# Two V tiles projected behind the mean's projection, fifteen kept on chip for later stores

## The edit

The last two V tiles (62 and 63, those of the block LAST_Q) are no longer projected ahead of x's and the mean's projection. Tile 62 and two passes of tile 63 follow the mean's projection, the third pass of tile 63 follows the turn of the normalised x. Their context block has a fourth place in CS. Tiles 49 to 57 are evicted into WF[:, 1] instead of the ring, and tiles 58 to 63 into the ring; these fifteen are stored by SyncE's queue, after WA[:, 0:6144] (query, key and value weights) has landed. WA is loaded in two parts, the output projection's 1 MB after the last tile. Expert 1's weights wait until the nine tiles in WF[:, 1] are stored.

```diff
@@ -68,6 +68,20 @@
         if self.passed.get(name, 0) < value:
             self.passed[name] = value
             self.e.wait_ge(self.sems[name], value)
+
+
+KEPT = range(2 * NST - 15, 2 * NST - 6)
+LAST_Q = NST - 1
+
+
+def ring_place(r):
+
+    return r if r < KEPT.start else r - len(KEPT)
+
+
+def cs_place(q):
+
+    return 3 if q == LAST_Q else q % 3
 
 
 def pair_v(n):
@@ -139,7 +153,7 @@
         W0 = sb("W0", [P, 4096], over=life)
         AR = sb("AR", [P, 12288], over=life)
         early = ExitStack()
-        CS = sb("CS", [P, 3, 2, NC, GT], F32R, early)
+        CS = sb("CS", [P, 4, 2, NC, GT], F32R, early)
         early.close()
         WA = sb("WA", [P, 8192], over=life)
         life.close()
@@ -184,6 +198,11 @@
 
         wraw = WF[:, 0].rearrange("p m f -> p (m f)")[:, 0:2048]
         VR = RAW[:, :, :].rearrange("p r f -> p (r f)").rearrange("p (r n) -> p r n", r=6)
+        VKEPT = WF[:, 1].rearrange("p m f -> p (m f)").rearrange("p (r n) -> p r n", r=len(KEPT))
+
+        def v_place(r):
+            return VKEPT[:, r - KEPT.start] if r in KEPT else VR[:, ring_place(r) % 6]
+
         sums = small[:, 0:4 * NG]
         csum = small[:, 400:404]
         w0 = W0[:, :].rearrange("p (m c n) -> p m c n", m=2, c=NC)
@@ -287,19 +306,29 @@
             e.dma_start(W0[:, :], a["l0x"]).then_inc(S["d_l0x"], 16)
             for r in (R_L0X, R_L0V, R_L0O):
                 load_bias(r)
-            w.wait_ge("early_mm", 2 * NST)
-            e.dma_start(WA[:, :], a["l0a"]).then_inc(S["d_wa"], 16)
-            w.wait_ge("x_bias", 2)
-            load_bias(R_XO)
-
             def load0(x):
                 if x >= 2:
                     w.wait_ge(*lo0(x - 2, 1))
                     w.wait_ge(*lo0(x - 2, 2))
                 e.dma_start(WF[:, x % 2].rearrange("p m f -> p (m f)"), a["l0f"][x]).then_inc(S[f"d_f{x % 2}"], 16)
 
+            w.wait_ge("early_mm", 2 * LAST_Q)
+            e.dma_start(WA[:, 0:6144], a["l0a"][:, 0:6144]).then_inc(S["d_wa"], 16)
+            w.wait_ge("d_wa", 16)
             w.wait_ge("wk_pool", NC)
             load0(0)
+            for r in KEPT:
+                w.wait_ge("early_out", r + 1)
+                e.dma_start(vscr[r], v_place(r)).then_inc(S["d_vkept"], 16)
+            w.wait_ge("early_mm", 2 * NST)
+            e.dma_start(WA[:, 6144:8192], a["l0a"][:, 6144:8192]).then_inc(S["d_wao"], 16)
+            for r in range(KEPT.stop, 2 * NST):
+                w.wait_ge("early_out", r + 1)
+                e.dma_start(vscr[r], v_place(r)).then_inc(S[f"d_v{ring_place(r) % 6}"], 16)
+            w.wait_ge("x_bias", 2)
+            load_bias(R_XO)
+
+            w.wait_ge("d_vkept", 16 * len(KEPT))
             load0(1)
             w.wait_ge("x_abias", 2)
             load_bias(R_AO)
@@ -314,7 +343,7 @@
                 e.dma_start(RAW[:, g % 3, :], a["ctx"][g]).then_inc(S[f"d_raw{g % 3}"], 16)
 
             for b in range(6):
-                w.wait_ge(f"d_v{b}", 16 * len(range(b, 2 * NST, 6)))
+                w.wait_ge(f"d_v{b}", 16 * len(range(b, ring_place(2 * NST), 6)))
             for g in range(3):
                 load_ctx(g)
             for x in range(2, 17):
@@ -401,23 +430,29 @@
                 if u != 4:
                     w.wait_ge("xt_act", (1, 2, 4, 5, 0, 7)[u])
 
+            def early_v(r, parts):
+                q, j = r // 2, 128 * (r % 2)
+                w.wait_ge("early_hi", q + 1)
+                if r >= 3:
+                    w.wait_ge("early_out", r - 2)
+                for z in parts:
+                    xh, wh = PASSES[z]
+                    if wh:
+                        w.wait_ge("wv_dve", 3)
+                        w.wait_ge("wv_pool", 1)
+                    if xh:
+                        w.wait_ge("early_lo", q + 1)
+                    for c in range(NC):
+                        w.wait_ge("wkv_hi", c + 1)
+                        m = e.matmul(bank(5 + r % 3), CS[:, cs_place(q), xh, c, j:j + 128], WKV[:, 2 + wh, c, :],
+                                     start=(z == 0 and c == 0), stop=(z == 2 and c == 3))
+                    if z == 2:
+                        m.then_inc(S["early_mm"], 1)
+
             for n in range(NPAIR):
                 for r in pair_v(n):
-                    q, j = r // 2, 128 * (r % 2)
-                    w.wait_ge("early_hi", q + 1)
-                    if r >= 3:
-                        w.wait_ge("early_out", r - 2)
-                    for z, (xh, wh) in enumerate(PASSES):
-                        if wh:
-                            w.wait_ge("wv_dve", 3)
-                            w.wait_ge("wv_pool", 1)
-                        if xh:
-                            w.wait_ge("early_lo", q + 1)
-                        for c in range(NC):
-                            w.wait_ge("wkv_hi", c + 1)
-                            m = e.matmul(bank(5 + r % 3), CS[:, q % 3, xh, c, j:j + 128], WKV[:, 2 + wh, c, :],
-                                         start=(z == 0 and c == 0), stop=(z == 2 and c == 3))
-                    m.then_inc(S["early_mm"], 1)
+                    if r // 2 < LAST_Q:
+                        early_v(r, range(3))
                 if n == 8:
                     turn_x(0)
             wait_xt(0)
@@ -431,10 +466,14 @@
             for c in range(NC):
                 m = e.matmul(bank(4), SBC[:, c, :], w0[:, 1, c, :], start=(c == 0), stop=(c == NC - 1))
             m.then_inc(S["mean_mm"], 1)
+            early_v(2 * LAST_Q, range(3))
+            early_v(2 * LAST_Q + 1, range(2))
 
             def attention(A):
                 u = A.u
                 turn_x(1 + 3 * u)
+                if u == 0:
+                    early_v(2 * LAST_Q + 1, (2,))
                 wait_xt(1 + 3 * u)
                 w.wait_ge(A.d_w, 16)
 
@@ -442,6 +481,8 @@
                     z = 2 * c + qk
                     if z >= 2:
                         w.wait_ge("qk_out", 8 * u + z - 1)
+                    elif u == 0:
+                        w.wait_ge("early_out", 2 * LAST_Q + 1)
                     o = 512 * qk + 128 * c
                     for k in range(NC):
                         m = e.matmul(bank(6 + qk, 0, 256), A.wq[:, k, o:o + 128], XT[:, k, :],
@@ -496,6 +537,8 @@
                 def project_out(c, i):
                     w.wait_ge("amix_out", 4 * u + c + 1)
                     w.wait_ge("sc_max", 3 * (4 * u + 3) + 1)
+                    if u == 0:
+                        w.wait_ge("d_wao", 16)
                     m = e.matmul(bank(2 + i), A.ATT[:, c, 128 * i:128 * i + 128], A.wo[:, c, :],
                                  start=(c == 0), stop=(c == NC - 1))
                     if c == NC - 1:
@@ -752,15 +795,15 @@
             for c in range(NC):
                 z = slice(512 * c, 512 * c + 512)
                 e.activation(WKV[:, 2, c, :], wraw[:, z], ACT.Copy).then_inc(S["wkv_hi"], 1)
-            for n in range(NPAIR + 5):
+            for n in range(NPAIR):
                 for r in pair_v(n)[0:2:2]:
                     q = r // 2
                     g = 3 * q + 2
                     src = AR[:, 2048 * (n % 4) + 1024 * (g % 2):][:, 0:1024]
                     w.wait_ge(f"d_c{n % 4}", 16 * (n // 4 + 1))
-                    if q >= 3:
+                    if 3 <= q < LAST_Q:
                         w.wait_ge("early_mm", 2 * (q - 3) + 2)
-                    e.activation(CS[:, q % 3, 0].rearrange("p c j -> p (c j)"), src, ACT.Copy).then_inc(S["early_hi"], 1)
+                    e.activation(CS[:, cs_place(q), 0].rearrange("p c j -> p (c j)"), src, ACT.Copy).then_inc(S["early_hi"], 1)
                 if n in (12, 15, 18, 21):
                     c = (n - 12) // 3
                     if c == 0:
@@ -768,8 +811,9 @@
                     z = slice(512 * c, 512 * c + 512)
                     e.activation(WKV[:, 0, c, :], wraw[:, z], ACT.Copy).then_inc(S["wkv_hi"], 1)
                 for r in pair_v(n - 5):
-                    w.wait_ge("early_out", r + 1)
-                    e.dma_start(vscr[r], VR[:, r % 6]).then_inc(S[f"d_v{r % 6}"], 16)
+                    if r < KEPT.start:
+                        w.wait_ge("early_out", r + 1)
+                        e.dma_start(vscr[r], v_place(r)).then_inc(S[f"d_v{r % 6}"], 16)
                 if n == 11:
                     move_xt(0)
 
@@ -933,18 +977,21 @@
                 w.wait_ge("wkv_hi", c + 1)
                 e.tensor_tensor(WKV[:, 3, c, :], wraw[:, z], WKV[:, 2, c, :].bitcast(F32),
                                 ALU.subtract).then_inc(S["wv_dve"], 1)
-            for n in range(NPAIR + 1):
-                if n < NPAIR:
-                    w.wait_ge(f"d_c{n % 4}", 16 * (n // 4 + 1))
-                    e.tensor_reduce(
-                        sums[:, 8 * n:8 * n + 8], AR[:, 2048 * (n % 4):2048 * (n % 4) + 2048].rearrange("p (g f) -> p g f", f=GT),
-                        axis=AX.X, op=ALU.add).then_inc(S["sums"], 1)
+            def early_out(r):
+                w.wait_ge("early_mm", r + 1)
```

(25 more changed lines are left out.)

## The computation

```python
x = x + L0_xattn(layernorm(x), ctx)   # ln(x) @ W[:, :512].T + mean(ctx) @ W[:, 512:].T + b
x = x + L0_attn(layernorm(x))         # 16 heads, causal window of 128, then Wo
x = x + L0_ffn(layernorm(x))          # top 4 of 16 experts, plus a shared one
x = x + L1_xattn(layernorm(x), ctx)   # K = ctx @ Wk + bk, V = ctx @ Wv + bv, 16 heads, softmax over 25088 rows
x = x + L1_attn(layernorm(x))         # shifted windows of 128
x = x + L1_ffn(layernorm(x))          # top 2 of 8 experts
```

## Baseline

| what | value |
| --- | --- |
| median of three runs | 2655.68 us (2654.76 to 2655.82) |
| profiled execution's own time | 2655.65 us |
| its span | 2653.9 us |
| TensorE matmul busy | 2607.3 us, 98% of the span |
| granted TensorE clock, mean | 0.993 of full speed |
| DMA, first three slices of 66 us | busy 9 tenths or more, 385 to 399 GB/s |
| stores v_scr<-RAW, 64 of 256 KB | 7.5 us from issue to landing, median |
| load WA<-in_l0a, 4096 KB | issued at 188.15 us, 14.3 us to landing |

### Its profile

How to read it: one execution, slowest core, us unless ns; L and a number is a source line. 1 busy time by engine, 2 the same in 40 slices (tenths; PEclk the granted TensorE clock), 3 DMA queues, 4 the chain that set the end, 5 groups by cost and what they waited for, 6 DMA issues and landing times.

```text
span 2653.9 us, 59616 instructions
## 1 busy us (share of the span) xinstructions
PE 2607.3 (98%) x21096; PEld 2203.0 (83%) x21096; DVE 1968.5 (74%) x3882; ACT 1866.0 (70%) x6834; POOL 1272.1 (48%) x2200
## 2 busy tenths in 40 slices
PE   8998999999999999999999999999999998999998
PEld 6876999888888888888888888888888885799997
DVE  8876866587778777778777778777787776655555
ACT  2213444388888888888888888888888895345553
POOL 5532111256566556566556665565665553222222
PEclk9998999999999999999999999999999999999999
DMA  9993553566666666666666666666666653545452
GB/s 385 387 399 116 193 195 151 135 171 182 159 158 163 165 167 159 165 159 158 174 166 159 158 165 161 167 161 167 158 155 175 166 126 110 192 175 190 182 191 72
DMA packets 132300, 473.33 MB, mean 178 GB/s; under 512 B 31128, under 2 KB 31256, under 8 KB 124832
## 3 DMA queue, kind: packets, MB, share of 16 engines
q1 hardware_dynamic: 122592, 452.21, 58.9%
q10 hardware_dynamic: 9408, 17.31, 1.7%
HBM read 244.47 MB, written 17.30 MB: 99 GB/s over the span
## 4 chain that ended last, share of the span: by engine, by line
PE 97%; DVE 2%; ACT 1%; issue 0%; DMA 0%; POOL 0%; SPq 0%; DVEq 0%; POOLq 0%
PE PB L592 21%; PE PB L619 15%; PE PB L627 14%; PE PB L607 14%; PE PB L695 7%; PE PB L418 7%; PE PB L710 6%; PE PB L554 6%; PE PB L567 3%; PE PB L447 1%; PE PB L478 1%; ACT EE L858 1%; PE PB L454 1%; PE PB L499 0%; DMA AR<-in_ctx 0%
## 5 line engine op out<-in xcount | busy, mean ns | idle before, releaser
L858 ACT ACTIVATE EE<-PB,small 128x256 f32<-128x256 f32 x3136 | 1445.0, 482 | 203.5 <-DVE small L1252 190.4
L1252 DVE TENSOR_REDUCE small<-PB 128x2 f32<-128x512 f32 x1568 | 1031.1, 682 | 355.5 <-PE PB L619 355.3
L858 ACT ACTIVATION_READ_ACCUMULATOR EE<-PB,small 128x1 f32 x3136 | 664.8, 212 | 0.0
L1514 POOL TENSOR_TENSOR VS<-V,small 128x128 f32<-128x128 f32 x784 | 320.5, 409 | 700.6 <-DVE small L1258 693.1
L592 PE MATMUL PB<-CTX,WKV 128*128 128x256 f32 x4704 | 624.9, 282 | 0.0
L592 PEld LDWEIGHTS PB<-CTX,WKV 128*128 128x128 f32 x4704 | 588.5, 190 | 0.1
L619 PEld LDWEIGHTS PB<-QS,STK 128*128 128x128 f32 x3136 | 469.5, 190 | 124.9 <-issue 82.3
L619 PE MATMUL PB<-QS,STK 128*128 128x256 f32 x3136 | 555.8, 289 | 7.5 <-ACT EE L858 5.4
L607 PE MATMUL PB<-WKV,CTX 128*128 128x512 f32 x1584 | 432.6, 395 | 0.8 <-DVE V L1248 0.8
L627 PE MATMUL PB<-EE,VS 128*32 128x256 f32 x6272 | 381.5, 384 | 0.0
L607 PEld LDWEIGHTS PB<-WKV,CTX 128*128 128x128 f32 x1584 | 273.1, 190 | 37.0 <-DVE V L1248 1.2
(11 more groups left out here) (202 smaller groups left out, 2545.8 us busy)
## 6 DMA issues: line engine op xcount, KB each, us to landing
STK<-KHL SPq DMA_DIRECT2D x1568, 128.0 KB, 2.5
RW<-in_l1f SPq DMA_DIRECT2D x32, 2048.0 KB, 8.0
AR<-in_ctx SPq DMA_DIRECT2D x49, 1024.0 KB, 8.5
RAW<-in_ctx SPq DMA_DIRECT2D x98, 512.0 KB, 3.7
WF<-in_l0f SPq DMA_DIRECT2D x17, 2304.0 KB, 8.8
v_scr<-RAW ACTq DMA_DIRECT2D x64, 256.0 KB, 7.5
V<-v_scr SPq DMA_DIRECT2D x64, 256.0 KB, 2.9
WA<-in_l0a SPq DMA_DIRECT2D x1, 4096.0 KB, 14.3
```

Of the source, the lines that this page charges most:

```text
L858: m = e.activation(EE[:, b, s, :], bank(2 * (k % 2) + half, 256 * (s % 2), 256), ACT.Exp, bias=nm[:, b, s:s + 1], accum_out=su[:, b, s:s + 1])
L1252: e.tensor_reduce(nm[:, k % RING, 2 * half:2 * half + 2], bank(2 * (k % 2) + half).rearrange("p (s i) -> p s i", s=2), axis=AX.X, op=ALU.m ...
L1514: e.tensor_tensor(VS[:, b, :].rearrange("p (s d) -> p s d", s=4), V[:, t % 4, 128 * c:128 * c + 128].rearrange("p (s d) -> p s d", s=4), r ...
```

## Expected

The prediction took TensorE to bound the opening and summed 5.4 us of moved tiles, less 0.3 for the eviction, plus 2.5 of clock, to 7.6 us saved: 2648.1 us, range 2646.3 to 2651.0.

## On the chip

About level: a run takes 0.28% less time than it did.

| kernel | median us | lowest to highest | executions |
| --- | --- | --- | --- |
| before | 2655.05 | 2649.81 to 2655.82 | 7 |
| changed | 2647.42 | 2643.61 to 2648.60 | 7 |

The ratio is 0.9972, with a 95% interval of 0.9962 to 0.9981: 7.6 us faster by the medians. The profiled executions do not stand alike among their own: the changed one took 2643.61 us, its kernel's fastest, the one before 2655.65 us, close to its median.

A forecast was written before the change was run, and what follows sets the result against it.

The forecast's parts named there:

- The two tiles leave the path: Opening, before the projections: moving two V tiles into the gap behind the mean takes 5.4 us out of that stretch.
- The gap keeps the clock: Query projections behind the filled gap: the clock should hold, 24 matmuls taking 5.5 instead of 8.05 us, 2.5 us less.
- The new eviction ahead of the copy of x: VectorE, ahead of XT's copy: one added eviction of about 0.7 us, partly under the turn, counted as 0.3 us.
- The first projection's weights (W0) in time: Opening transfers: some ten V stores fewer, worth about 6.5 us, should land W0 before it is wanted at about 182.7 us.
- The way to the slower side: Kept tiles' stores drain singly at 7.5 us, expert 1's weights come late, TensorE idles after 271 us: about 2662 us.

## Afterwards

### Why the prediction was right

The forecast was 2648.1 us in a range of 2646.3 to 2651.0 us, and the change measured 2647.4 us: faster by 7.6 us where 7.6 was the sum. That the figure is met to the tenth is partly luck, as the last paragraphs of this section say. The main cause is shown: TensorE had an idle gap behind the mean's projection, and filling it with two V tiles of the stretch before it brings the projections behind it forward by 5.2 us at best (3.9 to 5.2 in the profiles), and keeps the clock at 2.4 GHz for the query projections behind it, worth another 2.8 us. In the profiles the gain at the end of the first 24 query and key matmuls is 7.89 us (213.32 against 205.43 us).

- **The two tiles leave the path.** Forecast: 5.4 us. The profiled execution shows x's projection 5.19 us earlier. With the tiles put back alone the kernel took 2654.92 us against 2655.44 before, so all of the gain needs the new order.
- **The gap keeps the clock.** Forecast: 2.5 us, from 24 matmuls in 8.05 us against 16 in 3.65. They took 5.23 us, 2.8 less, at a granted clock of 1.00 instead of 0.65. With the old order and 24 useless matmuls in the gap they took 5.22 us. From the start of x's projection to the end of these 24, the five profiles with the gap open gave 24.7 to 25.2 us, the four with it filled 22.3 to 22.5. With the tiles left out of the changed kernel the times said it too, once a later clock fall, in the second cross-attention, was out of the way by 12 useless matmuls put there: 2647.78 against 2645.23 us, with 5 us less work. The Trainium skill, page "TensorE: Matmul & The Clock Gate", section "Why this matters for your kernels", advises against idle gaps between bursts of matmuls, which fall back to half rate; the trace agrees for this gap, with 4.3 us idle in it and a clock of 0.65 behind it, as low as 0.50 over 199 to 205 us in the kernel with the tiles left out. It does not hold of every gap here: 3.87 us idle ahead of x's projection, in the changed kernel with its stores put back, left the clock at 1.00.
- **The new eviction ahead of the copy of x: this cost did not show.** Forecast: 0.3 us. From the end of the mean's projection to the first query matmul the changed kernel took 6.72 us, the kernel with useless matmuls, which needs no eviction there, 6.73, and the kernel before 6.84. The eviction ran beside the turn of x.
- **The first projection's weights (W0) in time: this step was mis-sized.** The prediction set their landing 6.5 us earlier, at about 179.8 us, by ten stores of 256 KB at 390 GB/s. They landed 3.5 us earlier in the profiled execution, at 182.79 us, and between 183.1 and 184.0 us in four other profiles that keep these tiles. In three of those four and in the changed kernel's own profile TensorE waited for them, by 0.5 to 1.6 us; that wait is the term the sum put at nothing. In the changed kernel's profile about half of its 0.5 us shows in x's projection itself, 7.11 us on the chain behind the wait against 6.87 before. The rate was not at fault: over this load's flight the transfers ran at 401 GB/s, against 402 before. The count of stores was: from the load's issue to its landing the kernel before moved 1.10 MB from ScalarE's queue, the bytes of about four stores and not of ten, and the changed kernel none. Worked out from these figures, 1.10 MB at 402 GB/s is an estimated 2.7 us, near the 3.3 us by which the load got faster. The direction held: with those stores put back alone the weights landed at 186.25 us, TensorE waited 3.9 us and the kernel took 2650.82 us. The Trainium skill, page "DMA: Bandwidth & Descriptors", section "Issuing engines are not separate DMA queues", says that transfers issued by ScalarE and SyncE run on the same 16 DMA engines and interleave; the trace agrees, as stores from ScalarE's queue delayed by 3.5 us a load in SyncE's.
- **The way to the slower side** was the drain of the kept tiles, with expert 1's weights late. They were asked for at 211.74 us, and TensorE waits for none of it up to the second layer; the nine stores overlapped, 9.9 us each, all issued within 5.6 us.

So the sum's errors cancelled in part: the wait for W0 takes 0.5 to 1.6 us back, while the clock gives 0.3 us more and the eviction's 0.3 us was not paid. In the profiled executions that leaves 7.89 us in the opening. Against the figure of 7.6 stand two others: with the later clock fall filled in both kernels the medians differ by 6.4 us, and the 95% interval of the measured ratio alone spans 5.0 to 10.1 us.

**Why the profiles differ by 12.1 us.** Up to the end of the first queries 7.89 us; in the gap ahead of the first expert and its first matmuls another 0.80, where the clock fell a little later in the changed kernel (the second turn 0.67 against 1.13 us, the first 72 expert matmuls 10.18 against 10.52); and 3.4 us in the second cross-attention, behind the wait ahead of its first scores. There TensorE waits for the last of the stacked queries to land, for 1.99 us in the kernel before, where the clock then fell; its windows (us, busy of PE, PEld, DVE, ACT, POOL, granted clock, DMA share, GB/s):

```profile
510.00:513.00 3.00, 1.07 (x5) 1.10 (x6) 0.26 (x1) 0.00 (x0) 0.00 (x0) 0.66 0.93 214
513.00:517.00 4.00, 4.00 (x18) 3.81 (x18) 1.71 (x4) 1.57 (x7) 0.00 (x0) 0.50 0.92 207
517.00:521.00 4.00, 4.00 (x26) 3.66 (x26) 2.70 (x7) 3.59 (x16) 0.83 (x3) 0.90 0.93 224
```

In the changed kernel's execution it did not (one window, 500 to 560 us):

```profile
500.00:560.00 60.00, 57.52 (x504) 48.51 (x505) 45.80 (x103) 48.62 (x203) 31.32 (x61) 1.00 0.64 164
```

No edit of the change touches this place, and the fall comes and goes: the stretch from the cross-attention's query projections to the normalisation behind it took 1731.3 to 1732.8 us in four profiles of different kernels with the fall and 1728.2 to 1728.5 in two without it. With 12 useless matmuls in that wait it took 1728.8 to 1729.1 us in all three profiles. Whether the change makes the fall rarer is not shown. If the executions without it are the lowest ones, up to 2645 us for the changed kernel and up to 2651 us for the kernel before, they are 2 of 7 there and 1 of 7, 3 of 29 and 7 of 20 here, too few and too uneven to tell; only one execution of each kernel was traced. So a part of the 7.6 us, such as the 1.2 us by which it exceeds the 6.4, may come from there.

### What to carry to other kernels

Look for an idle gap of the bounding engine that another engine's short chain makes, and fill it with independent work from the stretch before it; price the clock behind the gap too, from rows at both levels, as here it was worth half as much again as the work. Then ask what the shortened stretch had been hiding: here a load asked for at a fixed time became the next limit, and only taking other transfers out of its way kept the whole gain. When two single profiles differ by more than the medians do, split the difference by stage before explaining it.

### What the runs showed of the hardware

- 24 matmuls whose result nobody reads, put into the gap behind the mean's projection, gained 2.5 us: the second cross-attention's query projections start at 487.06 instead of 489.57 us.
- A wait of TensorE of 1.9 to 3.4 us lowered the clock behind it in some executions and not in others, even at the same length: 1.99 us with the fall, 1.89 and 2.20 us without it. Filled, it never did in three profiles. A longer one, 3.87 us at another place, did not lower it either in its one profile. What decides between the two was not tried.
- The same 2 MB load, asked for at 171.7 to 171.8 us by five kernels that keep the nine tiles on chip, took 11.1 to 12.3 us to land. With ScalarE's stores beside it, it took 14.4 and 14.5 us, at much the same total rate: 402 and 397 GB/s against 401 in the changed kernel.
